# A softplus from one activation function, or from a series and a logarithm that need no table of their own

**Profile.** The page is one execution under the profiler, slowest core; times in us unless marked ns, Lnnn a source line. Parts: engine busy times, 40 slices in busy tenths (PEclk is TensorE's granted clock), DMA queues, the critical chain, the costliest instruction groups (busy, mean ns, idle before and its releaser), DMA issues.

```text
span 1021.6 us, 11764 instructions
## 1 busy us (share of the span) xinstructions
PE 825.8 (81%) x4066; PEld 457.7 (45%) x4066; DVE 794.4 (78%) x953; ACT 593.0 (58%) x865; POOL 477.7 (47%) x280
## 2 busy tenths in 40 slices
PE   5767877473998989888777989996979799996887
PEld 2424545231553435564452435664454346663333
DVE  5778975797679887778798976749597988786963
ACT  3778889973287764443467746336245875534433
POOL 0546975685255524555246632454417645452000
PEclk8777987657899999997999989987898899998899
DMA  9577688776436527656336544663715766762000
GB/s 305 212 215 221 167 263 242 201 207 155 92 63 143 122 58 173 161 125 162 80 83 154 112 106 98 156 130 73 172 23 122 147 142 158 163 146 42 1 12 31
DMA packets 54814, 138.79 MB, mean 136 GB/s; under 512 B 7682, under 2 KB 8066, under 8 KB 54756
## 3 DMA queue, kind: packets, MB, share of 16 engines
q0 software_dynamic: 16128, 58.73, 30.3%
q1 hardware_dynamic: 38628, 79.32, 24.0%
HBM read 74.96 MB, written 4.35 MB: 78 GB/s over the span
## 4 chain that ended last, share of the span: by engine, by line
PE 33%; DVE 25%; DMA 13%; ACT 12%; issue 12%; POOL 4%; DVEq 0%; POOLq 0%; SPq 0%; ACTq 0%
PE bank L745 14%; DMA ACC<-W 12%; DVE W L1721 7%; PE bank L958 4%; DVE PB L1710 4%; PE bank L774 3%; POOL W L1565 2%; ACT DEC L1193 2%; DVE U L1679 2%; PE bank L793 2%; PE bank L974 2%; PE bank L830 2%; DVE BST L1656 2%; DVE HAM L1867 2%; DVE ARENA L1859 1%
## 5 line engine op out<-in xcount | busy, mean ns | idle before, releaser
L1565 POOL TENSOR_TENSOR W<-W,CROW 128x1024 f32<-128x1024 f32 x128 | 316.5, 2473 | 263.8 <-DVE W L1721 188.6
L1721 DVE TENSOR_TENSOR_SCAN W<-DEC,PB 128x1024 f32<-128x1024 f32 x125 | 285.8, 2286 | 9.9 <-issue 3.4
L1193 ACT ACTIVATE DEC<-DT,ACOL 128x511 f32<-128x511 f32 x250 | 159.9, 710 | 29.6 <-DVE W L1721 28.6
L1578 POOL DMA_DIRECT2D ACC<-W x112 | 98.5, 879 | 161.4 <-DMA ACC<-W 143.6
L1710 DVE TENSOR_TENSOR PB<-DU,PB 128x1024 f32<-128x1024 f32 x128 | 156.6, 1223 | 21.3 <-PE PB L914 17.0
L958 PE MATMUL bank<-W,ARENA 128*128 128x512 fp8e4 x512 | 130.9, 402 | 0.0
L914 PE MATMUL PB<-BC,ID 96*128 96x512 bf16 x128 | 51.3, 426 | 55.8 <-DVE W L1721 53.3
L1153 ACT ACTIVATE ARENA<-bank 128x512 f32<-128x512 f32 x56 | 32.7, 591 | 88.3 <-PE bank L745 46.8
L1859 DVE SCALAR_TENSOR_TENSOR ARENA<-bank,SDQ,ARENA 128x512 f32<-128x512 f32 x64 | 47.0, 740 | 39.2 <-ACT ARENA L1291 17.4
L958 PEld LDWEIGHTS bank<-W,ARENA 128*128 128x128 bf16 x512 | 46.5, 101 | 66.8 <-issue 24.9
L1291 ACT ACTIVATE ARENA<-bank,SDQ 128x512 f32<-128x512 f32 x64 | 43.3, 686 | 54.1 <-PE bank L958 53.8
(11 more groups left out here) (172 smaller groups left out, 1351.8 us busy)
## 6 DMA issues: line engine op xcount, KB each, us to landing
ACC<-W POOLq DMA_DIRECT2D x112, 512.0 KB, 4.9
CROW<-c_rows SPq DMA_DIRECT2D x128, 256.0 KB, 3.6
W<-in_wffn SPq DMA_DIRECT2D x27, 512.0 KB, 7.1
X<-in_wffn SPq DMA_DIRECT2D x21, 512.0 KB, 5.8
X<-in_x SPq DMA_DIRECT2D x7, 1024.0 KB, 8.3
out_dram<-X SPq DMA_DIRECT2D x16, 256.0 KB, 2.2
X<-in_ctxT SPq DMA_DIRECT2D x4, 512.0 KB, 4.9
ARENA<-in_x SPq DMA_DIRECT2D x1, 1024.0 KB, 6.2
```

What stands on the lines that cost most here:

```text
L1193: last = act.activation(to[:, i, 1:], DT[:, e, 1:], ACT.Exp, scale=ACOL[:, e, n:n + 1])
L1565: pool.tensor_tensor(w, w, CROW[u % 2][:, :].unsqueeze(1).broadcast_to([P, 2, L]), ALU.mult)\
L1578: pool.dma_start(ACC[accumulator(u)][:, :, :], w, accum_op=ALU.add).then_inc(y_summed, 16)
L1721: dve.tensor_tensor_scan(flat(W[u % 4]), flat(decay_of(u)), flat(PB[:, u % 2:u % 2 + 2, :]), 0.0, ALU.mult, ALU.add).then_inc(scan_done.se ...
```

**Timings so far.**

- median of 3 runs: 1023.4 us (1022.86 to 1023.97)
- the profiled execution: 1023.4 us
- its span in the profile: 1021.6 us
- mean granted TensorE clock: 0.895
- ACT_TABLE_LOAD, one: 1283 ns
- Softplus on 128 x 512: 16 times, 10.3 us busy in all

**Task.**

```python
x = silu(xc + conv_b[None, :, None])
x_dbl = jnp.einsum('bdl,ed->bel', x, x_proj_w)
dt_low, Bm, Cm = jnp.split(x_dbl, [dt_rank, dt_rank + d_state], axis=1)
dt = jnp.einsum('brl,dr->bdl', dt_low, dt_proj_w)
dt = jax.nn.softplus(dt + dt_proj_b[None, :, None])
A = -jnp.exp(A_log)
...
dA = jnp.exp(d[..., None] * A)
state = state * dA + (d * u)[..., None] * b[:, None, :]
```

**Change tried.** Softplus is no longer a function of ScalarE. With x = product plus bias it is relu(x) + log(1 + e), e = exp(-|x|). Where e is small a series in e is used in the logarithm's place. Per tile this takes five ScalarE operations (`step_size`: Abs and Relu from the bank, Exp in SBUF; `logs`: Square with a shift, Ln) and four VectorE operations (`softplus`: two scalar_tensor_tensor, a minimum, a sum into DT). All functions that ScalarE uses there are taken from the set that `exp_and_log` loads, and the loads of "softplus" are gone. The scratch tiles lie in X1 and ARENA.

Tiles 2 and 3 of batch b move from the end of the "r" points to the beginning of the step, on TensorE (right after `mean_square`) and on ScalarE (before `normed_columns`), and in the bank order. `DU_AFTER` goes from (28, 12) to (28, 5). Several waits now name the new semaphores.

```diff
-DU_AFTER = (28, 12)
+DU_AFTER = (28, 5)
...
+        EXS = [X1[:, 0, :], X1[:, 2, :], part(4608, 512), part(5632, 512)]
+        LOGS = [X1[:, 1, :], X1[:, 3, :], part(5120, 512), part(2048, 512)]
...
             def step_size(b, e):
-                key = (b, "dt", e)
+                key, ex = (b, "dt", e), EXS[e]
                 act.wait_ge(*R.full_at(*key))
-                act.activation(DT[:, e, :], R.bank(*key)[:, :], ACT.Softplus, bias=DTB[:, e:e + 1])\
+                if e == 0:
+                    act.wait_ge(*bc_parts.at(b))
+                act.activation(ex, R.bank(*key)[:, :], ACT.Abs, bias=DTB[:, e:e + 1]).then_inc(dt_raw.sem, 1)
+                act.activation(DT[:, e, :], R.bank(*key)[:, :], ACT.Relu, bias=DTB[:, e:e + 1])\
                    .then_inc(R.drained(*key), 1)
+                act.wait_ge(*dt_raw.at(b, e + 1))
+                act.activation(ex, ex, ACT.Exp, scale=-1.0).then_inc(ex_ready.sem, 1)
+
+            def logs(b, e):
+
+                if b:
+                    act.wait_ge(*dbu_done.at(b - 1, N * (e // 2 + 1)))
+                act.wait_ge(*ex_ready.at(b, e + 1))
+                act.activation(DU[:, e, :], EXS[e], ACT.Square, bias=SHIFTC[:, :], scale=THIRD_ROOT)\
+                   .then_inc(series_ready.sem, 1)
+                act.activation(LOGS[e], EXS[e], ACT.Ln, bias=ONEC[:, :]).then_inc(ln_ready.sem, 1)

             def decay(u):
...
-                if n == 0:
-                    for e in (2 * h, 2 * h + 1):
-                        act.wait_ge(*R.drained_at(b, "dt", e))
+                act.wait_ge(*dt_ready.at(b, 2 * h + 2))
...
@@ attention on ScalarE
                     if b + 1 < BATCH and g == 2:
-                        act.preload_act_table_set("softplus")
                         step_size(b + 1, 0)
                         step_size(b + 1, 1)
-                        exp_and_log()
                     decays(b, "a", g, 2)
...
                     keys_rows(b, g)
+                    if b + 1 < BATCH and g == 2:
+                        logs(b + 1, 0)
+                        logs(b + 1, 1)
...
@@ first_row on ScalarE
-                act.preload_act_table_set("softplus")
+                exp_and_log()
                 act.wait_ge(w_in, W_IN)
+                act.activation(ACOL[:, :, :], ACOL[:, :, :], ACT.Exp).then_inc(setup_a, 1)
                 x_proj(0)
-                for e in range(KT):
+                for e in range(2):
                     step_size(0, e)
-                exp_and_log()
-                act.activation(ACOL[:, :, :], ACOL[:, :, :], ACT.Exp).then_inc(setup_a, 1)
+                    logs(0, e)
                 rstd(0, 0)
+                for e in range(2, KT):
+                    step_size(0, e)
+                    logs(0, e)
...
@@ step on ScalarE
                     decays(b, "r", 0)
+                    for e in (2, 3):
+                        step_size(b, e)
                     if b > 1:
                         normed_columns(b)
                     decays(b, "r", 1)
+                    for e in (2, 3):
+                        logs(b, e)
                     decays(b, "r", 2)
...
                     decays(b, "q")
-                    act.preload_act_table_set("softplus")
-                    step_size(b, 2)
-                    step_size(b, 3)
                     act.preload_act_table_set("silu_and_others")
...
@@ GpSimd
-                pool.wait_ge(*R.drained_at(b, "dt", e))
-                if b:
-                    pool.wait_ge(*dbu_done.at(b - 1, N * (e // 2 + 1)))
+                pool.wait_ge(*dt_ready.at(b, e + 1))
...
@@ VectorE
+            def softplus(b, e):
+
+                ex, s, lg = EXS[e], DU[:, e, :], LOGS[e]
+                dve.wait_ge(*series_ready.at(b, e + 1))
+                dve.scalar_tensor_tensor(s, s, 1.0 - 0.75 ** 2 / 3, ex, ALU.add, ALU.mult).then_inc(sp_step.sem, 1)
+                dve.wait_ge(*ln_ready.at(b, e + 1))
+                dve.scalar_tensor_tensor(lg, ex, SMALL, lg, ALU.is_lt, ALU.add).then_inc(sp_step.sem, 1)
+                dve.wait_ge(*sp_step.at(b, 3 * e + 2))
+                dve.tensor_tensor(s, s, lg, ALU.min).then_inc(sp_step.sem, 1)
+                dve.wait_ge(*sp_step.at(b, 3 * e + 3))
+                dve.wait_ge(*R.drained_at(b, "dt", e))
+                dve.tensor_tensor(DT[:, e, :], DT[:, e, :], s, ALU.add).then_inc(dt_ready.sem, 1)
...
@@ attention on VectorE
                     masked(b, g, 2)
+                    if b + 1 < BATCH and g == 2:
+                        softplus(b + 1, 0)
                     units(b, "a", g, 5)
                     masked(b, g, 3)
+                    if b + 1 < BATCH and g == 2:
+                        softplus(b + 1, 1)
...
@@ first_row on VectorE
-                split(0)
                 dve.wait_ge(setup_a, 1)
                 setup_step(dve.tensor_scalar(ACOL[:, :, :], ACOL[:, :, :], -1.0, None, ALU.mult), False)
+                split(0)
+                softplus(0, 0)
+                softplus(0, 1)
                 normed(0, 0, XROWS[0], xn_ready)
                 units(0, "r", 0)
+                softplus(0, 2)
+                softplus(0, 3)
                 more_setup(setup_step)
...
@@ step on VectorE
+                if new:
+                    softplus(b, 2)
                 gate_shift(f)
                 units(b, "r", 3)
                 if b == 1:
                     normed(b, 0, XROWS[b], xn_ready)
+                if new:
+                    softplus(b, 3)
                 units(b, "r", 4)
                 gate_mixer(f)
```

More of the change, by code:

```diff
@@ L39 @@
 MAGIC = 12582912.0
+THIRD_ROOT = 3.0 ** -0.5
+SMALL = 2.0 ** -6
 UNITS = 2 * N
@@ L42 @@
 W_CONV, W_IN, W_MISC, W_ATTN = 16 * 2, 16 * 6, 16 * 9, 16 * 4
-SETUP_V = 13
+SETUP_V = 15
 class Signal:
@@ L206, in all_products @@
         out += on(four, [(f, "ms", GROUPS - 1)])
+        out += on(four, [(b, "dt", 2), (b, "dt", 3)])
         if b > 1:
@@ L219, in all_products @@
         out += on(four, [(b, "k", 1)])
-        out += on(four, [(b, "dt", 2), (b, "dt", 3)])
         held = row.index((f, "G", *HEAD_NORM_AT)) + 4
@@ L439, in decoder_layer @@
         MAGICN = sb("MAGICN", [P, 1])
+        SHIFTC = sb("SHIFTC", [P, 1])
+        ONEC = sb("ONEC", [P, 1])
         XBC = sb("XBC", [2 * N + RANK, L])
@@ L584, in decoder_layer @@
         bc_parts = signal("bc_parts", 1)
+        dt_raw = signal("dt_raw", KT)
+        ex_ready = signal("ex_ready", KT)
+        series_ready = signal("series_ready", KT)
+        ln_ready = signal("ln_ready", KT)
+        sp_step = signal("sp_step", 3 * KT)
+        dt_ready = signal("dt_ready", KT)
         du_ready = signal("du_ready", KT)
@@ L651, in residual_rows @@
                 if b + 1 < BATCH:
-                    sp.wait_ge(*bc_parts.at(b + 1))
-                    sp.wait_ge(*R.drained_at(b, "k2", 1))
+                    sp.wait_ge(*sp_step.at(b + 1, 6))
                 else:
@@ L688, in _ @@
             c_row(1)
-            sp.wait_ge(*bc_parts.at(0))
+            sp.wait_ge(*sp_step.at(0, 3))
             context(1)
@@ L1042, in step @@
                 if new:
+                    step_size(b, 2)
+                    step_size(b, 3)
                     if b > 1:
@@ L1081, in step @@
                 units(b, "r", 8)
-                if new:
-                    step_size(b, 2)
-                    step_size(b, 3)
                 for t in range(TT):
@@ L1221, in values @@
             def values(b, g):
+                if b and g == 0:
+                    act.wait_ge(*sp_step.at(b, 9))
                 drain((b, "v", g), homes(b, g)["v"].rearrange("p c d -> p (c d)"), R.bank(b, "v", g)[:, :])
@@ L1345, in projection @@
                 if not b and not g:
-                    act.wait_ge(*bc_parts.at(0))
+                    act.wait_ge(*sp_step.at(0, 6))
                 drain((b, name, g), homes(b, g)[name], R.bank(b, name, g)[:, :])
@@ L1543, in _ @@
             act.preload_act_table_set("silu_and_others")
-            act.wait_ge(setup_v, 3)
+            act.wait_ge(setup_v, 5)
             act.wait_ge(w_conv, W_CONV)
@@ L1616, in setup @@
                 step(dve.memset(EPSC[:, :], EPS), False)
+                step(dve.memset(ONEC[:, :], 1.0), False)
                 step(dve.memset(MAGICC[:, :], MAGIC), False)
                 step(dve.memset(MAGICN[:, :], -MAGIC), False)
+                step(dve.memset(SHIFTC[:, :], -0.75 * THIRD_ROOT), False)
                 step(dve.memset(ONES, 1.0), False)
```

**Estimate beforehand.** No single engine was taken as the bound, but whichever wait ends last in each place. First row 8.0, group 2 5.3, step starts 9.3, feed-forward starts -7.7: +14.9 on 1023.4 gives 1038.3 us, range 1027 to 1048.

**After the run.** Slower: a run takes 1.8% more time than it did.

| | before | after |
|---|---|---|
| median | 1023.68 us (1022.86 to 1028.56, 4 runs) | 1042.47 us (1041.08 to 1044.49, 4 runs) |
| ratio | | 1.0177, interval 1.0153 to 1.0202 |
| profiled execution, span | 1023.4, 1021.6 us | 1040.32, 1038.5 us |
| granted clock | 0.895 | 0.887 |

Slower by 1.8%: 18.8 us by the medians of the table, 16.9 by the two profiles. The ratio, 18.1 us on 1023.7, does not rest on these medians alone: 29 executions of the changed kernel are on record, from 1037.10 to 1046.23, so its profiled one is among the shortest. The prediction said 1038 (+14.9), range 1027 to 1048.

The account below looks back on a forecast made before the run.

Parts of the forecast that it names:

- First row: Batch 0's start: four tiles queue on ScalarE, first q product goes from 40.73 to 48.8, +8.0 us (7 to 11).
- TensorE's +8.0 is what passes on: First row: VectorE's unit 0 is +10, but 3.98 us idle ahead of unit 2 leaves TensorE's +8.0 to pass on.
- Group 2: Attentions' group 2: added logarithms and VectorE tiles cost +2.5, +2.2, +0.6 in batches 0, 1, 2; +5.3 (0 to 17).
- Step starts: Starts of steps 1 to 3: TensorE's dt matmuls 4.5 and VectorE's tile 2 before gate_shift 4.8, +9.3 (0 to 19).
- Feed-forward starts: Ahead of the first gate a load, two Softplus and four dt matmuls go: -2.6 in each step, -7.7 in all.
- Moving DU from unit 12 to 5: nothing: GpSimd: shifting 2.8 us of DU work costs nothing, since unit 16, first to need the products, comes after either.
- (a): Rival: first row's delay stays, VectorE's and TensorE's additions elsewhere vanish in idle time: 1026; chance 0.13.
- (c): Rival: ScalarE holds every place back, so removed loads and Softplus outside the first row count fully: 1014; 0.06 with other gains.
- (b): Rival: VectorE bounds wherever tiles come, 12 later tiles cost 35: 1061, half of it given as 1048; chance 0.09.
- (d): Rival: batch 1's delayed DU reaches the transfers and their sum reaches gate_mixer, +4.7: 1043; included in the forecast's 0.70.
- (e): Rival: Relu is not in the loaded set, two more table loads per tile: 1060 to 1079; chance 0.02.
- The drain at a table switch: Feed-forward starts: a Trainium skill rule adds about 1.38 us per switch, giving 1034; the forecast went by the rows without it.

Follow-up runs that it names:

- e3: Changed kernel with one VectorE operation per tile instead of four, without the series and the choice: 1033.55 us, ratio 1.0080 to the kernel before.
- e7: Changed kernel, first row reordered: XNT drains ahead of the last logarithms and decays, normed ahead of VectorE's first tile: 1040.55 us, ratio 1.0142 to the kernel before.
- e9: Changed kernel with e3's single VectorE operation per tile and e7's first-row order together: 1033.28 us, ratio 1.0099 to the kernel before.
- e2: Changed kernel with batch 0's four tiles made by the old Softplus and its two table loads: 1032.59 us, ratio 1.0075 to the kernel before.
- e12: Kernel before, Softplus kept; tiles 2 and 3 moved behind the projection in step 1, right after mean_square in step 3: 1020.16 us, ratio 0.9968.
- e11: Changed kernel with softplus of tile 2 behind gate_shift instead of ahead in steps 1 to 3: 1040.95 us, ratio 1.0173 to the kernel before.
- e10: Changed kernel with DU_AFTER back at (28, 12), nothing else: 1038.06 us, ratio 1.0133 to the kernel before.
- e1: Kernel before, old Softplus and loads kept, tiles 2 and 3 of batches 1 to 3 moved to the step's beginning: 1023.93 us, ratio 0.9987.
- e5: Kernel before, old places, Exp and Ln for each Softplus, no softplus loads, no added VectorE work; only time is read: 1021.91 us, ratio 0.9966.
- e8: Changed kernel plus a probe behind its last instruction: eight VectorE operations run alone, then beside GpSimd tensor_tensor; total time not compared.
- e4: Changed kernel, first row reordered: normed first, VectorE's tiles 2 and 3 after units 0 and 1, XNT drains earlier: 1049.88 us, ratio 1.0245 to the kernel before.

**Why the prediction was right in its number, and where its steps were wrong.**

- **Sizes of the operations.** ScalarE's tile: 3.0 forecast, 3.06 for the first tile (30.07 to 33.13). VectorE's: 2.9 forecast, 2.65 undisturbed (455.53 to 458.18); but its upper bound of 3.0 was false. Beside GpSimd one tile took 6.8 (two operations of 2.55 and 2.84 at 184 us, in batch 0's group 2).
- **First row: size right in part by luck, chain only half seen.** The delay on reaching unit 2 was 9.0, not 8.0. From unit 5 on it is 7.9, since the eight x-projection matmuls between took 5.15 in place of the 6.18 of before (4.95 to 6.62 in other kernels with this work), which nobody forecast. And "TensorE's +8.0 is what passes on" named one chain. There are two of nearly one length. TensorE's is 9.0 (q begins 7.8 later and takes 5.37 in place of 4.17); VectorE's is 12.4 less the 3.98 it used to idle, 8.4. It is so long because VectorE was held up three times beside the DU products, 3.0 in all: unit 0 was forecast at 47.5 and came at 49.76. e3 shortened VectorE's chain and e7 TensorE's, and neither moved unit 5; e9 shortened both and moved unit 4 by 4.4. Whoever had acted on the sentence would have built e7 and gained nothing in the first row. The cost of the new functions there, 10.4 by ratios, is e2's; in its profile it is 6.5 at unit 5 and 8.4 at the end.
- **Group 2.** In batch 0 +2.7 stands against the +2.5 forecast, but this does not show that the term was right: e12, with the old Softplus there, grows by as much. Batch 1 measured +4.2 for +2.2; one held-up operation (1.38 at 458.78) is part of it, and again e12 has 2.2 without the change. Batch 2 shows -1.2 for +0.6; its 5.40 of idle took both tiles.
- **Step starts.** TensorE's four matmuls were priced at 3.4 and took 3.78. Together 9.3 were forecast and 11.4 found, 1.5 of which is GpSimd's, below. The terms for the gate (2.8, 1.0, 1.0) had the wrong reason: e11 took tile 2 from ahead of the shift and nothing came back. In step 2 VectorE works through tiles 2 and 3 up to 0.34 us before `gate_mixer`; the two tiles fill the 4.08 of idle of the earlier trace rows, wherever among them the shift stands. From the last residual sum (487.05, then 505.86) to `gate_mixer` the shift grows by 0.9, so the 1.0 of this step was right in size.
- **Feed-forward starts.** -2.6 each, -7.7 in all; -6.8 at the first gates and -8.1 with what followed in step 3. In step 2 the first `gated` still waited 3.95 where 2.8 was forecast (2.93 in e10). e1 showed the return alone, with Softplus kept: 2.2 to 2.6 each.
- **"Moving DU from unit 12 to 5: nothing". This step failed.** It is 4.5 us by ratios and 3.5 in the profile (e10). The argument asked who waits for the products and never what runs beside them: `normed` on VectorE was stretched from 1.91 to 3.38, which is 1.5 of it. With DU where it was, the kernel takes 1038.06; the sum was 1038.3, but several other terms differ too, so this is chance and no proof that the rest was exact.
- **Rivals.** (a) and (c) are out by the result. (c) was also run by itself: without the loads, and with one logarithm for each tile, e5 gains 3.5; the rival had 9 in spite of four more ScalarE operations. (b) was given as 1048 when half true, but with half of its 35 its sum is 1023.4 + 10 + 17.5 - 7.7 = 1043, and that is nearer to the result than the forecast. By e3, 48 VectorE operations, 33 us of work by 0.69 each, were worth 9.9: no full price, but no idle time either. VectorE's idle time (span less busy time) fell from 227 to 196 us, where some 20 less were forecast. (d) also gave 1043, and not in this way: in step 2 `gate_mixer` waited 0.34 us, for ScalarE's gate and for no transfer. (e) is out: there are 39 loads, and none in a tile's chain. That agrees with the rule quoted from the Trainium skill, "ScalarE: Activation LUTs", Table sets.
- **The drain at a table switch.** The load at 558.40 begins 0.02 us after the activation before it ends (557.78 and 0.60), and the gate at 559.69 begins 0.01 after the load's end. The same page of the Trainium skill, What ACT_TABLE_LOAD costs, has a drain of 1.38 beside it; the trace shows no such gap on either side, so for this kernel the row's 1.28 stands.
- **Open.** Why the three VectorE operations of e3 are worth 9.9 by ratios and 5.0 in its profile; that the changed kernel was profiled in a short execution and e3 in a long one is part of it. Why TensorE's matmuls take longer in some stretches of some kernels: its granted clock from 200 to 240 us is 0.67 before, 0.50 after, 0.61 in e1, 0.66 in e2, but also 0.65 in e10, whose code up to there is that of the changed kernel. No run here sets it by itself.

**What to carry to other kernels.**

When a delay reaches a join, work out every queue that leads there. If two are within a microsecond, curing one alone is worth next to nothing, and an experiment on one alone looks as if the place didn't matter. Cost an elementwise operation by what runs beside it on GpSimd, not only by its own row, and when GpSimd work is moved, look at what VectorE does at the new time. A table load costs only where ScalarE is what others wait for: another place for the old function, with two loads more than before (e12), gained as much (3.3 us) as all ten loads taken out (3.5, e5), each good to 1.8 us. And before a small shift between two profiles is explained, look at how much the same stretch moves between kernels that share its code.

**What the runs showed of the hardware.**

VectorE and GpSimd exclude each other for some forms. On 128x512 float32 beside a GpSimd tensor_tensor of 2.3 to 2.8 us, two-source operations of VectorE with both sources in SBUF took up to 2.82 us against 0.68, and a tensor_scalar with one source 2.56 against 0.42 (e8). With one source in a PSUM bank nothing changed, 0.68. In e4 and in the changed kernel the held-up operation ended some 0.55 after GpSimd's, as if it had begun only then. It goes the other way too: at 48.59 in the changed kernel a DU product of 128x512 took 2.31 in place of 1.26, beside a one-source tensor_scalar of 1.28 that VectorE had begun at 48.49. The Trainium skill, "SBUF — State Buffer", Who interferes with whom, states this rule: a VectorE instruction with two SBUF inputs contends with a GpSimd instruction that reads SBUF, as does one in a two-port mode, and the one that starts first holds the ports to its end. By that rule, the traces agree, and they add the price: up to 2.2 us for an operation of 0.7.

Four matmuls of dt took 3.78 us right behind `mean_square`, where the granted clock shows 0.50 (1.2 GHz), and 1.98 behind the projection, after 16 us of matmuls without a gap, at 1.00 (2.4 GHz, e12).
